# Delta-rule layer on eight cores: key copies spread between product copies, one clear moved to GpSimd, four scan half steps among the substitution steps

### Which function is being tuned?

```python
def _delta_rule(q, k, v, beta):
    q = q * dk ** (-0.5)
    S0 = jnp.zeros((b, h, dk, dv), dtype=v.dtype)
    def step(S, inp):
        q_t, k_t, v_t, b_t = inp
        v_new = (v_t - jnp.einsum('bhd,bhdm->bhm', k_t, S)) * b_t[..., None]
        S = S + jnp.einsum('bhd,bhm->bhdm', k_t, v_new)
        o_t = jnp.einsum('bhd,bhdm->bhm', q_t, S)
        return (S, o_t)
    ...
```

### What was edited?

The eight key copies of image 0 stand one by one behind the copies of products 7 to 14, those of image 1 behind 15 to 22. The writes of the identity for images 2 and 3 go behind products 8 and 9, the copy of image 0's inverse behind product 12. GpSimd clears the second wide inverse behind its substitution. W, V and T of the first two images stand later among the products, and the odd-head sums later among VectorE's slots. VectorE takes the first scan's half steps 0 to 3 behind slots 58 to 61. The order of the work beside the first scan's half steps changes with that.

```diff
-        FIRST_PE = {19: [("W", 0)], 22: [("V", 0)], 25: [("T", 0)], 29: [("W", 1)], 31: [("V", 1), ("T", 1)]}
-        FIRST_ACT = {19: [("w", 0)], 22: [("v", 0)], 25: [("t", 0)], 29: [("w", 1)], 31: [("v", 1), ("t", 1)]}
-        FIRST_DVE = {42: ("w", 0), 45: ("v", 0), 50: ("w", 1), 53: ("v", 1)}
-
-        BESIDE = ("L2 b2 y3,L3 b3 y3,y3,W20 W21,W22 W23,V20 V21 w2,V22 V23,W30 v2 W31,T2 W32,t2 W33,V30 w3 V31,V32 V33,v3 T3,t3",
+        FIRST_PE = {24: [("W", 0)], 26: [("V", 0)], 28: [("T", 0)], 30: [("W", 1)], 31: [("V", 1), ("T", 1)]}
+        FIRST_ACT = {24: [("w", 0)], 26: [("v", 0)], 28: [("t", 0)], 30: [("w", 1)], 31: [("v", 1), ("t", 1)]}
+        FIRST_DVE = {45: ("w", 0), 48: ("v", 0), 51: ("w", 1), 53: ("v", 1)}
+        SCAN_AMONG = {58: 0, 59: 1, 60: 2, 61: 3}
+
+        BESIDE = ("y3,y3,y3,L2 b2 y2,L3 b3 y3,y3,W20 W21,W22 W23,V20 V21 w2,V22 V23 W30,v2 W31 W32,T2 W33 V30,t2 w3 V31 V32,V33 v3 T3 t3",
...
@@ place, on SyncE
-                if n == 0:
-                    sp.wait_ge(s_eye, 5)
-                else:
-                    sp.wait_ge(s_y, CLEARED)
+                sp.wait_ge(s_eye, 5 + n)
@@ GpSimd, behind its substitution and ahead of the masks
+            pool.wait_ge(path.s_kkp, NB)
+            pool.wait_ge(s_g, number(0, GROUPS))
+            nc.gpsimd.memset(inv[1][:, :, :], 0.0).then_inc(s_eye, 1)
@@ VectorE, behind each slot
+                if slot in SCAN_AMONG:
+                    scan(0, SCAN_AMONG[slot])
             for what, *of in REST:
-                if what in DO:
+                if what in DO and not (what == "s" and of[0] == 0 and of[1] in SCAN_AMONG.values()):
                     DO[what](*of)
@@ ScalarE
-            def clear_second():
-                sc.wait_ge(path.s_kkp, NB)
-                sc.wait_ge(s_g, 3 * GROUPS)
-                A(inv[1], causal[:, 0:P].unsqueeze(1).to_broadcast([P, MB, P]), ACT.Copy, scale=0.0
-                  ).then_inc(s_y, 1)
...
-                if m == GROUPS - 1:
-                    y_in(2)
-                    y_in(3)
-                    keys_one_head(0, range(HB), s_again)
-                if m == 2 * GROUPS - 1:
+                if m in (GROUPS, GROUPS + 1):
+                    y_in(m - GROUPS + 2)
+                if m == 12:
                     y_out(0)
-                    sc.wait_ge(s_g, 2 * GROUPS)
-                    keys_one_head(1, range(HB), s_again)
-                if m == 3 * GROUPS - 1:
-                    clear_second()
+                done, head = divmod(m + 1, GROUPS)
+                if done in (1, 2):
+                    if head == 0:
+                        sc.wait_ge(s_g, done * GROUPS)
+                    keys_one_head(done - 1, (head,), s_again if head == HB - 1 else None)
```

More of the change, by code:

```diff
@@ L1372, in delta_rule @@
     Y_IN, Y_OUT = {2: 1, 3: 2}, {0: 3}
-    CLEARED = 4
     assert QUADS * MB == P and CT * HB == H and GROUPS % CT == 0
@@ L1435, in delta_rule @@
         s_one = sem("d_lane_y0_is_one")
-        s_y = sem("d_lane_y_moved_then_second_inverse_wide_cleared")
+        s_y = sem("d_lane_y_moved")
         s_inv = [sem(f"d_substitution_step{i}") for i in range(TOGETHER + 1)]
```

### Where does the old version spend its time?

The page is one execution under the profiler, slowest core; times in us unless marked ns, Lnnn a source line. Parts: engine busy times, 40 slices in busy tenths (PEclk is TensorE's granted clock), DMA queues, the critical chain, the costliest instruction groups (busy, mean ns, idle before and its releaser), DMA issues. The chain is left out here.

```text
span 609.1 us, 9437 instructions; the slowest of 8 cores (600.0 to 609.1 us)
## 1 busy us (share of the span) xinstructions
PE 527.8 (87%) x3850; PEld 414.3 (68%) x3850; DVE 351.4 (58%) x774; ACT 201.1 (33%) x311; POOL 167.4 (27%) x195
## 2 busy tenths in 40 slices
PE   9999978989988987877868568897976899999997
PEld 7776656656665655655657567585865788888885
DVE  6153576755798367748899865954265233343422
ACT  0024323502532151233484766250013222222221
POOL 0200100217141701504377899900000120201100
PEclk9998799989999769987959788698799699999999
DMA  6501001000000000000064343004400000000000
GB/s 166 154 1 53 2 0 29 26 1 18 2 1 18 1 0 2 18 1 17 36 104 105 40 104 70 1 2 118 160 1 1 19 18 17 19 17 2 0 18 17
DMA packets 43836, 21.02 MB, mean 35 GB/s; under 512 B 30591, under 2 KB 42385, under 8 KB 43793
## 3 DMA queue, kind: packets, MB, share of 16 engines
q1 hardware_dynamic: 43572, 20.36, 13.1%
q10 hardware_dynamic: 221, 0.06, 0.1%
HBM read 15.17 MB, written 5.24 MB: 34 GB/s over the span
## 5 line engine op out<-in xcount | busy, mean ns | idle before, releaser
L2282 PE MATMUL m_pH<-lanes_then_lead_in,head_then_expert_weights 128*128 128x256 f32 x256 | 62.9, 390 | 0.0
L54 POOL TENSOR_TENSOR idle_pool<-idle_pool 1x1 f32<-1x1 f32 x14 | 4.8, 344 | 207.3 <-DVE ln_mv L784 205.7
L2291 PE MATMUL m_pY<-head_then_expert_weights,m_hid 128*128 128x256 f32 x256 | 60.3, 379 | 0.0
L2186 DVE SCALAR_TENSOR_TENSOR m_acc<-m_pY,m_gate,m_acc 128x256 f32<-128x256 f32 x56 | 24.5, 479 | 59.7 <-PE m_pY L2291 59.7
L2282 PEld LDWEIGHTS m_pH<-lanes_then_lead_in,head_then_expert_weights 128*128 128x128 f32 x256 | 48.8, 195 | 7.7 <-issue 1.3
L2227 ACT ACTIVATE m_hid<-m_pH,m_bi 128x256 f32<-128x256 f32 x64 | 26.8, 470 | 82.5 <-PE m_pH L2282 82.5
L2291 PEld LDWEIGHTS m_pY<-head_then_expert_weights,m_hid 128*128 128x128 f32 x256 | 48.4, 190 | 6.5
L818 DVE TENSOR_TENSOR att<-p_ab,causal 128x768 f32<-128x768 f32 x32 | 30.4, 951 | 30.6 <-PE p_ab L1200 30.5
L1600 POOL TENSOR_TENSOR d_qk_causal<-d_qk_causal,causal 128x512 f32<-128x512 f32 x32 | 39.4, 1278 | 0.0
L1200 PE MATMUL p_ab<-feats 64*128 64x256 f32 (+1 forms) x256 | 31.0, 363 | 7.1 <-DVE att L818 7.1
L1200 PEld LDWEIGHTS p_ab<-feats 64*128 64x128 f32 x256 | 23.0, 194 | 18.8 <-DVE att L818 9.4
(11 more groups left out here) (290 smaller groups left out, 1099.3 us busy)
## 6 DMA issues: line engine op xcount, KB each, us to landing
head_then_expert_weights<-in_w_in SPq DMA_DIRECT2D x1, 2048.0 KB, 12.1
head_then_expert_weights<-in_w_dn SPq DMA_DIRECT2D x1, 2048.0 KB, 17.6
xin<-in_x SPq DMA_DIRECT2D x12, 132.0 KB
xin<-in_x SPq DMA_DIRECT2D x24, 65.0 KB
scr_lanes_k<-d_kk_of_chunks SPq DMA_DIRECT2D x3, 512.0 KB, 4.1
scr_h<-h SPq DMA_DIRECT2D x4, 256.0 KB, 2.4
lanes_then_lead_in<-scr_lanes_k SPq DMA_DIRECT2D x8, 128.0 KB, 3.7
d_squares<-scr_lanes_k SPq DMA_DIRECT2D x8, 128.0 KB, 3.7
```

What stands on the lines that cost most here:

```text
L2186: last = nc.vector.scalar_tensor_tensor(acc[:, t, :], pY[e % 2][:, t, :], gate[parity][:, t, e:e + 1], (acc if e else h3[parity])[:, t, :] ...
L2282: last = mm(pH[e % 2][:, f, :], wi[:, e, c, f * P:(f + 1) * P], xT[parity][:, c, :], start=(c == 0), stop=(c == CT - 1))
L2291: last = mm(pY[e % 2][:, t, :], hid[:, e % 2, c, t * P:(t + 1) * P], wd[:, e, c, :], start=(c == 0), stop=(c == CT - 1))
```

### What were the times without the change?

| What | us |
| --- | --- |
| time, median of 3 runs (611.95 to 612.14) | 612.04 |
| the profiled execution's own time | 610.9 |
| its span on the slowest core | 609.1 |
| spans of the eight cores | 600.0 to 609.1 |
| VectorE busy in 318 to 344, 344 to 356, 356 to 381, 381 to 393 | 24.48, 11.01, 13.36, 11.32 |
| TensorE busy in the same stretches | 17.74, 6.94, 22.33, 9.24 |

### Did it help?

Change in run time: -0.85%.

The changed kernel took 605.46 us, median of 4 runs (604.56 to 607.32), against 612.04 (611.95 to 612.14): a ratio of 0.9915 with a 95% interval of 0.9888 to 0.9943. By the medians it is faster by 6.6 us, inside the range that was given; the ratio goes by the fast runs alone, and by it the gain is some 5.2 us. The profiled execution took 605.19 us, its slowest core, core 4 again, 603.4 us (592.4 to 603.4 over the cores).

What follows compares the result with a forecast made beforehand. The prediction took VectorE to bound the kernel where the change acts. From 612.0 us it took 9 us of idle time and added 4.5 us given back, for 607.5 us, range 604.5 to 610.3.

Steps and rivals of the forecast that it cites:

- VectorE bounds the stage and idles for ScalarE: Substitution steps: VectorE works almost without pause, except 5.42 and 5.74 us waiting for ScalarE before odd-head sums of w.
- The products come out 6 to 8 us earlier: Products of the substitution stage: with key copies spread between product copies, they should be out some 6 to 8 us earlier.
- ScalarE stands about 3 us: On ScalarE, before the first inverse's copy: it will now wait about 3 us.
- The way to a slower kernel that the prediction named: Evenly paced products leave TensorE at low clock, w and v come late, waking work delays the scan: 614 us; slower 0.08.
- Nine of the 11.2 us go: VectorE's idle time before the odd-head sums: about 9 of 11.2 us go, first scan's first state written near 383.5.
- The clear on ScalarE is part of the delay: ScalarE is late partly because it clears a wide tile for 3.61 us; the change gives that to GpSimd.
- 4.5 us are given back in the first scan: First scan: added waking matmuls, the second transpose's new place and later half steps with more parts cost 4.5 us together.
- the 1 to 1.5 us for later half steps with more parts of W and V: First scan's later half steps carry three parts of w or v instead of two: 1 to 1.5 us more.
- the added waking matmuls and the second transpose's new place: First scan: 0.5 to 1.0 us for each of three added half steps with waking matmuls, about 1 us for the transpose.
- The second scan and what follows only shift: From the second scan on: everything only shifts in time, with no term of its own in the sum.

### Why was the prediction right in its result, and where it missed?

**What made the kernel faster.** Times here count from slot 31, VectorE's first substitution step of images 2 and 3, and products are numbered 0 to 31. The main cause is the spread of ScalarE's key copies between the product copies. Put into the kernel before without the rest of the change it gave 604.38 us against 610.03, a ratio of 0.9912 (0.9887 to 0.9938); the whole change gave 0.9915 (0.9888 to 0.9943). The chain shows in that run: product 23 comes earlier, the clear of the second wide inverse, which has to wait for it as the product reads its keys from the same space, starts 5.0 us earlier, the load behind the clear leaves 5.0 us earlier, W of the second image starts 5.2 us earlier, and with it the first scan's first state, 43.2 us after slot 31 instead of 48.3. VectorE's idle time fell from 11.2 to 6.0 us. On the slowest core of each kernel 5.2 of the 6.3 us between their spans (609.1 and 602.8) stand at that first state. The two identity writes and the first inverse's copy, about 1 us each, moved along with the keys; no run separates them from the keys.

It is enough for the gain, and not shown to be needed: with the keys in blocks again and all else of the change left in, the ratio was 0.9902, and W of the second image started at 28.8. That the later places of W and V, which no longer stand ahead of product 23, and the clear on GpSimd bring W there together is argued and not shown, as no run has just these two; for either of them alone the ratio's interval takes in 1 (0.9957 to 1.0005 and 0.9952 to 1.0005).

**VectorE bounds the stage and idles for ScalarE.** Right: its 11.2 us of idle time at the odd-head sums fell to 3.1, and the first state followed the start of the second image's W in every run, by the medians 14.9 us behind it with the odd-head sums in their old slots, 14.0 to 14.4 with the new ones, 12.1 with the first half steps among the slots (the kernel with only the clear moved has 16.9, mostly as W's own matmuls took 3.67 us there, not 2.02).

**The products come out 6 to 8 us earlier; ScalarE stands about 3 us.** Right: the last product's copy starts 29.4 us after slot 31 instead of 37.5, 8.1 us earlier, and the stand before the first inverse's copy was 2.89 us. In-order work is what makes both happen: the Trainium skill (TensorE: Matmul & The Clock Gate, the section on the array's architectural detail) says of ScalarE and VectorE that they are strict first-in, first-out, and this trace agrees, as no product's copy passed the waiting one in those 2.89 us, though TensorE had finished two products by 340.35 us: their copies start at 342.94 and 344.03, behind the inverse's at 341.41. The way to a slower kernel that the prediction named, evenly paced products that leave TensorE at the low clock, did not come: the granted clock was 0.50 from 344 to 349.4 us, but 1.00 from 349.5 to 376.6, and W of the second image took 2.02 us as before.

**Nine of the 11.2 us go.** Right in sum: 9.9 us at the first state. But 1.9 of them are the half steps taken among the slots: with the first scan alone back in its old order the first state came at 40.2 instead of 38.4. The idle time itself gave 8.1.

**The clear on ScalarE is part of the delay.** This attribution was wrong. With nothing else changed, on GpSimd it began at the same moment, since it waits for product 23 on either engine, and took 3.51 instead of 3.61 us; put back on ScalarE it cost the changed kernel 0.8 us at the first state and nothing in the time.

**4.5 us are given back in the first scan.** Mis-sized against the kernel before: between the two first states lie 35.75 us before and 38.57 after on core 4, so 2.8 us. By half steps, from differences of their starts: 0.7 in the first three, where both kernels have waking matmuls (those without use, which stand there to keep TensorE busy), 1.4 in the next three, where the change has waking matmuls and transposes, 1.1 in the following six, and 0.4 won in the last two. So the 1 to 1.5 us for later half steps with more parts of W and V came out at 1.1, while the added waking matmuls and the second transpose's new place, put at 2.5 to 4 us, cost 2.1. Against the old order in the same kernel it is not less but more: with the first scan's old order put back into the changed kernel the distance was 31.6 us, so the new order costs 6.9 there, the clock included, and brings 1.9. The kernel before was itself slow here. Its windows from the thirteenth half step to the second scan's first state, 23 records of the same work on core 4 and then on core 7 (the third number from the end is the granted clock):

```profile
418.70:428.25 9.55, 6.63 (x23) 4.37 (x23) 2.74 (x5) 0.00 (x0) 0.00 (x0) 0.58 0.76 222
```

```profile
411.60:418.20 6.60, 3.70 (x23) 2.65 (x23) 2.73 (x4) 0.00 (x0) 0.00 (x0) 1.00 1.00 333
```

The granted clock was 0.58 on core 4 and 1.00 on core 7, and the stretch took 9.55 and 6.60 us. The prediction's sum had no term for that.

**The second scan and what follows only shift.** This step failed. From the second scan's first state to the first expert matmul core 4 took 48.37 us before and 50.82 after, and from there to the end 132.48 and 134.11: 4.1 us lost. By the medians over the eight cores 2.6 us are lost in the first of these stretches (48.6 and 51.2) and nothing in the second (132.8 in both kernels), so the 1.6 us of the second are this core's own and not shown to be the change's. TensorE's timeline of the kernel before, late in the second scan:

```profile
453.90 1.15 PE L1934 MATMUL p_ab<-qkv_of_images,g_k_tok 32*128 32x128 f32 x8 [1.09 <-DVE qkv_of_images L1662]
455.83 1.06 PE L1916 MATMUL p_c<-d_state,qkv_of_images 128*32 128x128 f32 x8 [0.78 <-DVE d_state L1667]
456.82 0.66 PE L1980 MATMUL p_ab<-ident,d_squares 128*128 128x128 f32 x4
457.77 1.13 PE L1949 MATMUL p_pair<-qkv_of_images,lanes_then_lead_in 128*128 128x128 f32 x8 [0.29 <-DVE qkv_of_images L1662]
```

The same work in the changed kernel:

```profile
444.27 1.45 PE L1929 MATMUL p_ab<-qkv_of_images,g_k_tok 32*128 32x128 f32 x8 [1.09 <-DVE qkv_of_images L1662]
446.51 1.92 PE L1911 MATMUL p_c<-d_state,qkv_of_images 128*32 128x128 f32 x8 [0.78 <-DVE d_state L1667]
448.35 1.12 PE L1975 MATMUL p_ab<-ident,d_squares 128*128 128x128 f32 x4
449.30 2.04 PE L1944 MATMUL p_pair<-qkv_of_images,lanes_then_lead_in 128*128 128x128 f32 x8
```

The order of the work and the waits of 1.09 and 0.78 us are the same; three of the four groups took 1.7 to 1.8 times as long, the first 1.3 times. The windows of these stretches, before and then after, give the granted clock as 1.00 and 0.64:

```profile
453.80:462.60 8.80, 7.63 (x100) 6.47 (x101) 3.13 (x6) 1.89 (x3) 0.00 (x0) 1.00 0.01 2
```

```profile
444.00:453.40 9.40, 8.35 (x92) 6.89 (x92) 2.55 (x5) 1.21 (x2) 0.00 (x0) 0.64 0.01 2
```

The sum on core 4: 9.9 won, 2.8 and 4.1 given back, 2.7 by which the core was ahead at slot 31 for no reason of the change: 5.7 us, which is 609.1 - 603.4. By the medians over the cores it is 9.9 won, 2.9 and 2.6 given back, some 4.4 us, where the middle of the spans fell by 4.6 (606.1 to 601.5). The forecast of 607.5 came near in part by luck: an oversized give-back in the first scan stood for losses in the second, which it had put at nothing.

**What stays open.** Why the clock falls where it does. In the kernel before seven cores took 34.1 to 35.8 us from the first scan's first state to the second's and one took 31.4, with the same program. As the time is that of the slowest of eight cores, a part that speeds up most cores can leave it unchanged: with only the odd-head sums moved to later slots, seven cores ended at 597.6 to 602.2 us in the profiled execution and one at 610.6. Over eight executions of that kernel the middle of the spans was 600.8 us against 605.2 in the kernel before, nearly the change's own 600.0, while the time stayed at 611.34; on those seven cores the first scan took 31.6 us to the second's first state where the median before is 35.7. So on most cores the clock in the first scan is worth about as much as the chain through the key copies, and a time alone doesn't tell the two apart. Whether the old order of the first scan, put into the changed kernel, makes it faster still (601.20 us, ratio 0.9800 to 0.9944) is likely by the stages and not shown by the times.

### What carries over to other kernels?

Break up a long run of independent work on an in-order engine and place its parts one by one between the short copies for which another engine waits; here ten microseconds of key copies cost five on a chain that ran through a clear and a load on other engines. Before moving an operation to another engine, look at what it waits for: a clear that waits for the same product on either engine starts no earlier by the move. Starting a chain of half steps early pays only if the work that goes with them doesn't come between them: here the first state came 1.9 us earlier and the second scan 4.9 us later, with the clock's part in that not separated.

### What did the runs show of the hardware?

- Equal TensorE work differs by its clock from core to core and from kernel to kernel: the eleven records that make the second scan's first state took 3.8 us at a granted clock of 0.50 and 2.1 us at 1.00, and in both cases the engine had idled twice shortly before (1.56 and 0.78 us, and 1.44 and 1.51 us). The two are the levels of 1.2 and 2.4 GHz. The Trainium skill (TensorE: Matmul & The Clock Gate, on what is actually happening) has two states for idle and for busy stretches, 1.2 and 2.4 GHz, and says that the watch on activity doesn't restart with a kernel; the two durations agree with the two levels, and the core that differed under the same program agrees with the second statement, without proving it.
- Waking matmuls that start beside a new state stand in the scan's path in full: three of them took 2.93 us at a granted clock of 0.50 in both kernels. In the kernel before they began 1.71 us ahead of the first state (390.79 and 392.50), and the first half step took 3.10 us; in the changed kernel they began 0.18 us ahead of it (379.72 and 379.90), and it took 4.23.
- GpSimd cleared 128x4096 float32 values in 3.51 us, ScalarE, by a copy scaled with zero, in 3.61.
